# Moving loads, weight scaling and key projections in an eight-core transformer layer

**Profile.** The page is one execution under the profiler, slowest core; times in us unless marked ns, Lnnn a source line. Parts: engine busy times, 40 slices in busy tenths (PEclk is TensorE's granted clock), DMA queues, the critical chain, the costliest instruction groups (busy, mean ns, idle before and its releaser), DMA issues.

```text
span 1477.4 us, 20572 instructions; the slowest of 8 cores (1465.9 to 1477.4 us)
## 1 busy us (share of the span) xinstructions
PE 1334.5 (90%) x6370; PEld 612.6 (41%) x6496; DVE 1074.2 (73%) x1272; ACT 682.3 (46%) x1010; POOL 528.5 (36%) x466
## 2 busy tenths in 40 slices
PE   2899999898999998986766699999999998899998
PEld 1344444443444443332322244444444455344443
DVE  4389898998999972895599998999899877011111
ACT  4567877575888766764423332354225422300000
POOL 3224343555433442455166533443343423100000
PEclk9899999999999999999889899999999999999999
DMA  9697989788543467587674552725534258894991
GB/s 285 209 240 202 254 224 244 214 223 230 159 127 101 118 222 169 162 219 240 221 175 127 136 122 100 150 64 115 137 115 102 71 137 162 180 196 117 187 195 71
DMA packets 273866, 248.38 MB, mean 168 GB/s; under 512 B 224848, under 2 KB 224864, under 8 KB 273760
## 3 DMA queue, kind: packets, MB, share of 16 engines
q1 hardware_dynamic: 235200, 115.92, 37.0%
q0 software_dynamic: 30928, 108.05, 22.2%
q10 hardware_dynamic: 7632, 23.10, 5.0%
HBM read 129.56 MB, written 64.49 MB: 131 GB/s over the span
## 4 chain that ended last, share of the span: by engine, by line
PE 47%; DVE 21%; issue 14%; DMA 10%; ACT 4%; POOL 3%; DVEq 1%; SPq 0%; ACTq 0%; POOLq 0%
PE ps L1474 16%; PE ps L1521 10%; PE ps L1503 7%; PE ps L1492 6%; DVE val L1020 5%; DVE scl L1005 4%; DVE bnb L971 3%; PE ps L1321 3%; PE ps L1354 2%; DVE scl L1008 2%; DVE inv L1011 2%; DMA val<-w_gate 2%; PE ps L1396 2%; DMA xo<-x_all 2%; DMA val<-w_up 2%
## 5 line engine op out<-in xcount | busy, mean ns | idle before, releaser
L1321 PE MATMUL ps<-w,xT 128*128 128x512 bf16 x1997 | 457.9, 384 | 35.0 <-ACT vext L773 9.6
L1189 POOL TENSOR_TENSOR out<-val,scl 128x1024 bf16<-128x1024 f32 x126 | 246.9, 1959 | 499.1 <-DVE val L1023 498.8
L1474 PE MATMUL ps<-rg,xqT 128*128 128x512 bf16 (+1 forms) x1509 | 314.8, 367 | 28.3 <-DVE val L1130 26.6
L1321 PEld LDWEIGHTS ps<-w,xT 128*128 128x128 bf16 x2048 | 198.9, 99 | 268.2 <-issue 49.5
L1474 PEld LDWEIGHTS ps<-rg,xqT 128*128 128x128 bf16 x1536 | 150.7, 99 | 188.0 <-issue 40.3
L1013 DVE TENSOR_TENSOR val<-val,inv 128x1024 f32<-128x1024 f32 x126 | 198.0, 1571 | 13.8 <-DVE inv L1011 0.9
L797 ACT ACTIVATE mag<-val 128x1024 f32<-128x1024 f32 x126 | 132.2, 1051 | 119.7 <-DVE val L1013 118.4
L1023 DVE SCALAR_TENSOR_TENSOR val<-mag,val 128x1024 f32<-128x1024 f32 x126 | 162.6, 1290 | 13.4 <-DVE val L1020 0.5
L1020 DVE SCALAR_TENSOR_TENSOR val<-mag,val 128x1024 f32<-128x1024 f32 x126 | 164.7, 1307 | 7.8 <-ACT mag L797 7.7
L1005 DVE TENSOR_REDUCE scl<-val 128x64 f32<-128x1024 f32 x126 | 152.1, 1207 | 15.2 <-DMA val<-w_gate 6.7
L1521 PE MATMUL ps<-wd,hqT 128*128 128x512 bf16 x689 | 151.5, 379 | 1.8 <-DVE yo L1144 1.0
(11 more groups left out here) (93 smaller groups left out, 1225.2 us busy)
## 6 DMA issues: line engine op xcount, KB each, us to landing
xb<-x_all SPq DMA_DIRECT2D x64, 512.0 KB, 5.7
cst<-conv_wT SPq DMA_DIRECT2D x32, 512.0 KB, 6.7
val<-w_gate POOLq DMA_DIRECT2D x22, 512.0 KB, 5.9
val<-w_up POOLq DMA_DIRECT2D x22, 512.0 KB, 6.4
val<-w_down POOLq DMA_DIRECT2D x22, 512.0 KB, 4.7
hqd<-out POOLq DMA_DIRECT2D x44, 256.0 KB, 2.6
xo<-x_all SPq DMA_DIRECT2D x16, 512.0 KB, 5.5
oad<-xo POOLq DMA_DIRECT2D x16, 512.0 KB, 3.4
```

The lines of the kernel that those rows point to most:

```text
L1189: engine.tensor_tensor(blk(out[sl][:]), blk(val[sl][:]), scl[sl][:].unsqueeze(2).broadcast_to([128, 64, QB]), ALU.mult).then_inc(G_out, 1)
L1321: mm = engine.matmul(bank[:], xt[:, kc, i * 128:(i + 1) * 128], wq_[part, kc][:, hh * 512:(hh + 1) * 512], start=kc == 0, stop=kc == 7)
L1474: mm = engine.matmul(bank[:, 0:w], xqT[kc][:, t * 128:(t + 1) * 128], ring[occ % 2][m][kc][:, 0:w], start=kc == 0, stop=kc == 7)
```

**Timings so far.**

| | before |
|---|---|
| time, median of 3 | 1483.01 us (1475.7 to 1490.14) |
| the profiled execution | 1479.0 us, span 1477.4 us |
| spans of the 8 cores | 1465.9 to 1477.4 us |
| TensorE busy (matmul) | 1334.5 us, 90% |
| VectorE busy | 1074.2 us, 73% |
| ScalarE busy | 682.3 us, 46% |
| GpSimd busy | 528.5 us, 36% |
| TensorE busy, 80 to 546 us (`kv`) | 451.71 of 466 us |
| TensorE busy, 620 to 716 us (`proj`) | 70.15 of 96 us |
| TensorE busy, 716 to 840 us (first units) | 88.75 of 124 us |
| TensorE busy, 840 to 1000 us | 157.23 of 160 us |
| TensorE busy, 1320 to 1477 us (`down`) | 151.57 of 157 us |

**Task.**

```python
xn  = layernorm(x)                          # x: (2, 8192, 1024) f32
# branch 1: attention and convolution MLP on xn
a   = rmsnorm(xn, scale1)
q, k, v = split(a @ qkv_w.T)                # 16 heads of 64
q, k = exp(-0.5*q*q), exp(-0.5*k*k)
kv  = einsum('bhnd,bhne->bhde', k, v)
z   = 1 / (einsum('bhnd,bhd->bhn', q, k.sum(2)) + 1e-6)
x1  = xn + gamma * ((q @ kv * z) @ proj_w.T + proj_b)
h   = gelu(rmsnorm(x1, scale2) @ conv1_w.T + conv1_b)      # 2048 wide
br1 = x1 + gamma * (h @ conv2_w.T + conv2_b)
# branch 2: MLP with 4-bit block quantization (blocks of 16) of inputs and weights
g   = silu(Q(xn) @ Q(w_gate).T) * (Q(xn) @ Q(w_up).T)      # 2816 wide
br2 = Q(g) @ Q(w_down).T
y   = x + br1 + br2
```

**Patch.** Three things are moved. First, in `proj`, `conv1` and `conv2` beats SyncE issues the loads of `cst` behind the other loads of the beat and no longer ahead of them, and tiles 4 to 7 of `cst` are loaded one beat later. Second, `c1_fold` of tiles 4 to 15 goes from VectorE to ScalarE, behind ScalarE's own work of the first three `unit` beats; all waits on these folds follow it (semaphore `A_c1`). Third, TensorE makes the keys of tiles 0, 1 and 2 before the values of tile 0, ScalarE squares and exponentiates them in that order, and the five PSUM banks are given out in the new order. From tile 3 on the order is the old one.

```diff
-    for at_load, at_op, f0, f1 in [(b - 8, b - 4, 0, 4), (b - 4, b, 4, 8), (b, b + 1, 8, 12),
+    for at_load, at_op, f0, f1 in [(b - 8, b - 4, 0, 4), (b - 3, b, 4, 8), (b, b + 1, 8, 12),
                                    (b, b + 2, 12, 16), (b + 2, b + 3, 16, 20)] + [
...
+    halves = [(t, k) for t in range(3) for k in (0, 1)]
+    halves += [(t, k) for t in range(3) for k in (2, 3)]
+    halves += [(t, k) for t in range(3, T_all) for k in range(4)]
+    half_at = {h: i for i, h in enumerate(halves)}
     def kv_bank(t, k):
-        return (0, 1, 2, 3, 7)[(4 * t + k) % 5]
+        return (0, 1, 2, 3, 7)[half_at[t, k] % 5]
...  SyncE: ring_load
             elif occ == 1:
-                sp.wait_ge(V_c1, 16)
+                sp.wait_ge(A_c1, 12)
...  SyncE: cw_load
-                if e < 16:
+                if e < 4:
                     sp.wait_ge(V_c1, e + 1)
+                elif e < 16:
+                    sp.wait_ge(A_c1, e - 3)
...  SyncE: beats
-            for f in fold_loads.get(b, []):
-                cw_load(f)
+            if kind == 'unit':
+                for f in fold_loads.get(b, []):
+                    cw_load(f)
...  at the end of a proj beat, behind xo_load, ring_load and x2T_load
+                for f in fold_loads.get(b, []):
+                    cw_load(f)
...  ScalarE
+        def c1_fold(f):
+            kc = c1_order[f // 2]
+            ac.wait_ge(P_pj, 2 * T_own)
+            ac.wait_ge(L_cw[fold_st[f]], 16 * fold_use[f])
+            ac.wait_ge(L_const[1], 16)
+            engine.activation(c1[kc][:, (f % 2) * C:(f % 2 + 1) * C], cst[fold_st[f]][:],
+                              AF.Copy, scale=s2c[:, kc:kc + 1]).then_inc(A_c1, 1)
...
                 if t == 0:
-                    turned(2)
-                    turned(3)
+                    for k in range(3):
+                        k_square(k, 0)
+                        k_square(k, 1)
+                        if k == 1:
+                            turned(2)
+                            turned(3)
+                        k_phi(k)
...
+            for f in fold_ops.get(b, []):
+                if 4 <= f < 16:
+                    c1_fold(f)
             if b:
                 for it in by_beat[b - 1]:
                     item_g(it)
...  VectorE
             for f in fold_ops.get(b, []):
-                if f < 16:
+                if f < 4:
                     c1_fold(f)
...  TensorE
+        def keys(t):
+            for hh in range(2):
+                free_bank(t, hh)
+                project(B[kv_bank(t, hh)], t, 1, hh, P_k)
...
                 if t == 0:
...
+                    keys(0)
+                    keys(1)
+                    for n in (2, 3):
+                        turn(n)
+                    pe.wait_ge(A_tr, 4)
+                    pe.wait_ge(V_tr, 4)
+                    keys(2)
+                    pe.wait_ge(V_wv, 8)
+                elif t >= 3:
+                    keys(t)
                 if t >= 2:
                     kv(t - 2)
...
+                values(t)
...
             elif kind == 'conv1':
                 g, q = a
-                pe.wait_ge(V_c1, 16)
+                pe.wait_ge(V_c1, 4)
+                pe.wait_ge(A_c1, 12)
```

More of the change, by code:

```diff
@@ L322, in build_nc @@
     V_c1 = sem('v_c1')
+    A_c1 = sem('a_c1')
     V_max = sem('v_max')
@@ L672, in sync_program @@
             elif kind == 'conv2':
+                for f in fold_loads.get(b, []):
+                    cw_load(f)
                 if a % 4 == 0 and a // 4 + 1 < NGO:
                     x2T_load(a // 4 + 1)
+            elif kind == 'conv1':
+                for f in fold_loads.get(b, []):
+                    cw_load(f)
             elif kind == 'drain' and a == 0:
@@ L868, in scalar_program @@
                 t = a
-                k_square(t, 0)
-                k_square(t, 1)
-                k_phi(t)
                 if t == 0:
-                    turned(2)
-                    turned(3)
+                    for k in range(3):
[6 more added lines that the diff above has]
+                elif t >= 3:
+                    k_square(t, 0)
+                    k_square(t, 1)
+                    k_phi(t)
                 ns = norms_of.get(b, [])
@@ L940, in scalar_program @@
                         if e < 16:
-                            ac.wait_ge(V_c1, e + 1)
+                            ac.wait_ge(A_c1, e - 3)
                         else:
@@ L1046, in c1_fold @@
             kc = c1_order[f // 2]
[L1047 to L1050, removed]
+            ve.wait_ge(P_q, NQ)
             ve.wait_ge(L_cw[fold_st[f]], 16 * fold_use[f])
@@ L1249, in oat_load @@
                 gp.wait_ge(V_xn2, T_own)
-                gp.wait_ge(V_c1, 16)
+                gp.wait_ge(A_c1, 12)
                 gp.wait_ge(G_c2, 16)
@@ L1324, in project, with free_bank, values @@
             mm.then_inc(done, 1)
+        def free_bank(t, k):
+            at = half_at[t, k]
+            if at >= 5:
+                t0, k0 = halves[at - 5]
+                if k0 < 2:
+                    pe.wait_ge(A_ksq, 2 * t0 + k0 + 1)
+                else:
+                    pe.wait_ge(A_v, 2 * t0 + k0 - 1)
+        def keys(t):
+            for hh in range(2):
+                free_bank(t, hh)
+                project(B[kv_bank(t, hh)], t, 1, hh, P_k)
+        def values(t):
+            for hh in range(2):
+                free_bank(t, 2 + hh)
+                project(B[kv_bank(t, 2 + hh)], t, 2, hh, P_v)
         def turn(n):
```

**Forecast.** The prediction saw three bounds: xo loads in the projection tiles, VectorE in the first units, TensorE's waits at the start. Its terms gave 14 + 1 + 4 = 19 us, 1483 - 19 = 1464 us, range 1452 to 1477.

**Outcome.** Faster: a run takes 0.73% less time than it did.

| | before | after |
|---|---|---|
| time, median | 1484.1 us | 1474.05 us |
| ratio to before (95% interval) | | 0.9927 (0.9906 to 0.9948) |
| spans of the 8 cores in the profiled execution | 1465.9 to 1477.4 us | 1454.2 to 1471.9 us |

The ratio leaves out two executions of each kernel that took 5 to 10% longer than the others.

A forecast was written before the change was run, and what follows sets the result against it.

The forecast's parts named there:

- xo ahead of cst: In the projection tiles, 620 to 716 us: ScalarE's xo wait falls from 17.20 to 3.50 us, about 14 us off the path.
- an earlier xo tile: In the projection tiles: the xo load at 653 us no longer stands behind cst, worth 0 to 3 us, counted as 1.
- the folds: In the first units: VectorE loses 8.2 us of folds to ScalarE; cst loads still have to come, so 4 us counted.
- The early keys: At the start: they fill TensorE's 6.94 us wait for value weights, but its wait for a transposed tile lengthens: 0 us.
- The way to a slower time: First units: ScalarE waits for cst before the next SiLU, its 15 us on the path: 1498 us; over 1% slower 0.04.
- What is won stays won: Behind 840 us: TensorE is 98% busy, so what is won earlier is kept.

**Why the prediction was half right.**

The main cause of the measured 10 us: VectorE lost twelve folds in a stretch that it paced. Moving the folds alone brought 8.0 us (ratio 0.9946), moving the loads alone 4.6 us (ratio 0.9969), and both together, without the early keys, about 10 us (ratio 0.993). The intervals of the two shares overlap (3.7 to 12.5 us and 2.1 to 7.3 us); that the folds are the larger one is clearer from the traces, where the first `down` matmul, counted from the first query matmul, came 7.0 us earlier with the folds alone and 1.9 us earlier with the loads alone (medians of the cores).

The prediction added 14 us for xo ahead of cst, 1 us for an earlier xo tile and 4 us for the folds to 19 us. That the time still lies inside its range is partly luck: the first two terms were about 10 us too large, and the third, by the median, 4 us too small.

**The term that was mis-sized: xo ahead of cst.** The prediction took 14 us off the path, since ScalarE's wait for the last but one of its xo tiles would fall from 17.20 us to that of the tile before, and 1 us more for an earlier tile. The mechanism came as said: that tile no longer waits for xo (it waits 1.01 us, for VectorE), the last tile was normalised 10.7 us earlier and TensorE began the units 10.4 us earlier. The step that failed is "about 14 us come off the path": with the load order changed alone the kernel won 4.6 us. What the first units need is not TensorE's start but ScalarE's first SiLU, and ScalarE reaches it only when it has summed the squares of the last row tiles (L849). Each of these sums writes into one of two buffers `xn2`, through which the normalised row tile is also stored to memory; the store that frees the buffer was issued by ScalarE just before. Before, the cst loads issued from 689.73 us on ran mostly in the 17 us hole, where ScalarE issued no store of xn2, and the stores behind the hole took 2.0 to 2.8 us from issue to landing (medians of the cores). With the hole closed, six cst loads of together 3 MB run beside a store, and ScalarE's waits for stores in this stretch grew from 4.5 to 17.2 us (medians of the cores). The chain of waits of the changed kernel shows it, with the slowest store and the one just ahead of the SiLU:

```profile
699.00 8.33 DMA xn2d<-xn
707.41 1.16 ACT xn L849 x2
...
712.69 2.29 DMA xn2d<-xn
715.07 1.16 ACT xn L849 x2
...
718.45 0.61 ACT val L956
```

That slowest store, of the twelfth of the 16 row tiles, took 2.45 us before and 8.86 us after (medians of the cores). With the six cst loads cut to an eighth of their bytes it took 3.05 us, the first SiLU came 6.9 us earlier and the kernel took 1467.41 us (ratio 0.9894, 0.9862 to 0.9927), so a good part of the lost gain was in flight beside the stores. The Trainium skill, "DMA: Bandwidth & Descriptors", section "Queues, rings and completion order", says that each DMA engine goes round its queues packet by packet; by that, loads of SyncE can delay a store of ScalarE that sits in another queue. The traces agree in kind: the stores of this stretch took 2.0 us from issue to landing at best and 8.3 us at worst on the slowest core.

The 1 us for an earlier tile was not there either: the third of ScalarE's xo tiles was normalised 3.7 us earlier, but the sixth, just ahead of the hole, at 153.1 us from the first query where it had been 152.4 (medians of the cores).

**The term that was too small: the folds.** The prediction saw that VectorE sets the pace of the first units and loses 8.2 us (9.0 in the trace, as the third group of four folds took 3.50 us), but counted 4 us because the cst loads might set the pace next. They did not: with the folds alone moved, ScalarE waited 0.3 us in all for cst on the slowest core, the stretch from the first SiLU to the first `c2_fold` became 5.5 us shorter, and the kernel won 8.0 us. The interval of that (3.7 to 12.5 us) still holds the 4 us; it is the trace that says more. ScalarE took 1.07 us for a fold (4.26 us for four) where VectorE took 0.68 us (2.73 us for four). The longer operation cost little, since most of it stood in ScalarE's idle time: in the first units of the changed kernel VectorE waited 0.2 to 3.0 us for ScalarE, 1.5 us on the slowest core.

**The early keys: 0 us, as forecast.** The wait for the value weights went (6.94 to 0.58 us) and came back as a longer wait for the transposed tile (5.03 to 15.86 us, on the slowest core of each). With the old order of keys the ratio was 0.993, with the new one 0.9927.

**The way to a slower time did not come.** It had ScalarE wait for cst tiles ahead of the next SiLU, with its 15 us of folds on the path. They took 13 us (twelve times 1.07 us) beside VectorE's work, and ScalarE waited for cst on three of the eight cores only, 0.3 to 2.8 us.

**What is won stays won.** The 10.3 us won at the first `c2_fold` were 10.5 us at the first `down` matmul, as the prediction said from TensorE's 98% behind 840 us.

**What to carry to other kernels.**

When a long wait is taken away, look at which other transfers had used it: here the cst loads ran inside the hole, and once it was closed they ran beside the stores of a two-buffer tile, whose landing became the next wait. Read the gain at the event that the next stage really needs (here ScalarE's first SiLU, 3.8 us earlier) and not at the engine with the most work (TensorE's start, 10.4 us earlier). Work moved off an engine that paces a stage is worth what it took there, at most, even where the new engine is slower at it, as long as that one has idle time at that point; here 5.4 us of 9.0 showed in the stretch.

**What the runs showed of the hardware.**

A product on VectorE that takes 1.23 us took 10.74 to 10.77 us in each of these kernels where GpSimd did four `c2_fold` at the same time, and 5.2 to 6.3 us beside two. GpSimd's timeline after, beside VectorE's row at 743.87 us above:

```profile
744.29 9.25 POOL L1271 TENSOR_TENSOR c<-cst,gamsb 128x1024 bf16<-128x1024 f32 x4
...
760.51 4.66 POOL L1271 TENSOR_TENSOR c<-cst,gamsb 128x1024 bf16<-128x1024 f32 x2
```

Both engines read two SBUF tiles there. The Trainium skill, "SBUF — State Buffer", section "Who interferes with whom", says that a VectorE instruction with two SBUF inputs contends with a GpSimd instruction that reads SBUF, and that one of them waits in full; the rows agree, and here VectorE waited for all four folds in a row: its row starts 0.42 us ahead of GpSimd's first fold and ends 1.1 us behind the fourth. The change left this as it was; no run took it away, so what it costs the kernel is not known.
